# Key projections of two attentions over two batches at once

**Profiler page.** One profiled execution on the slowest core, in us unless ns is written; L12 is line 12 of the kernel. 1 busy time (PEld: TensorE's weight loads), 2 busy tenths in 40 slices (PEclk: granted clock), 3 DMA queues, 4 the chain that ended last, 5 costly groups with the idle time before them and its releaser, 6 DMA issues.

```text
span 815.7 us, 18272 instructions; the slowest of 8 cores (807.3 to 815.7 us)
## 1 busy us (share of the span) xinstructions
PE 739.7 (91%) x5769; PEld 610.3 (75%) x5769; DVE 533.4 (65%) x1404; ACT 363.9 (45%) x759; POOL 131.8 (16%) x216
## 2 busy tenths in 40 slices
PE   4998999989999899999999996988999999987675
PEld 2776899878887799997888874875677777766443
DVE  2897467698888476663434335745877777686674
ACT  2676333265656322224343433435666565653111
POOL 3210242200000122210000015620000000002330
PEclk9999899999999999999999998999999999996655
DMA  7930000000000110000000000000000000000000
GB/s 193 328 116 2 2 1 2 2 1 2 1 2 1 51 55 1 3 1 2 2 1 2 1 2 0 2 0 2 2 1 2 1 2 1 2 1 1 0 14 13
DMA packets 4228, 16.69 MB, mean 20 GB/s; under 512 B 540, under 2 KB 3165, under 8 KB 3370
## 3 DMA queue, kind: packets, MB, share of 16 engines
q1 hardware_dynamic: 3994, 15.46, 6.1%
q10 hardware_dynamic: 144, 0.08, 0.0%
HBM read 15.01 MB, written 0.52 MB: 19 GB/s over the span
## 4 chain that ended last, share of the span: by engine, by line
PE 79%; issue 7%; DVE 7%; ACT 4%; POOL 2%; DMA 0%; DVEq 0%; ACTq 0%; POOLq 0%
PE banks L1036 10%; PE banks L1048 7%; PE banks L292 6%; PE banks L214 4%; PE banks L232 4%; PE banks L714 4%; PE banks L757 3%; PE banks L218 3%; PE banks L270 3%; PE banks L221 3%; PE banks L319 2%; PE banks L315 2%; PE banks L734 2%; PE banks L1621 2%; PE banks L698 2%
## 5 line engine op out<-in xcount | busy, mean ns | idle before, releaser
L1036 PE MATMUL banks<-part_xn_t,w 128*128 128x128 f32 x768 | 103.7, 279 | 0.3 <-DVE part_h L1135 0.3
L64 POOL TENSOR_SCALAR rstd<-moments 128x1 f32<-128x1 f32 x72 | 14.3, 198 | 541.5 <-DVE moments L58 541.1
L1036 PEld LDWEIGHTS banks<-part_xn_t,w 128*128 128x128 f32 x768 | 95.1, 195 | 1.4 <-issue 1.4
L292 PE MATMUL banks<-constants,part_probs 128*77 128x128 f32 (+1 forms) x512 | 74.3, 283 | 2.1 <-DVE part_probs L509 1.9
L1048 PE MATMUL banks<-w,part_h 128*128 128x128 f32 x512 | 75.3, 280 | 0.1
L501 DVE TENSOR_REDUCE part_total<-part_probs 128x8 f32<-128x616 f32 (+1 forms) x64 | 57.2, 894 | 23.6 <-ACT part_probs L436 22.8
L292 PEld LDWEIGHTS banks<-constants,part_probs 128*77 128x77 f32 (+1 forms) x512 | 61.6, 152 | 12.7 <-issue 11.9
L1048 PEld LDWEIGHTS banks<-w,part_h 128*128 128x128 f32 x512 | 64.8, 192 | 2.0 <-issue 1.4
L436 ACT ACTIVATE part_probs<-part_probs 128x616 f32<-128x616 f32 (+1 forms) x64 | 51.2, 800 | 30.3 <-DVE part_probs L589 29.9
L927 POOL TENSOR_TENSOR r_ex<-constants,r_shifted 128x8 f32<-128x8 f32 (+1 forms) x24 | 50.0, 2081 | 80.8 <-DVE r_shifted L923 80.8
L1148 DVE SCALAR_TENSOR_TENSOR x_all<-banks,part_gates,x_all 128x128 f32<-128x128 f32 x128 | 44.4, 347 | 25.2 <-PE banks L1048 20.8
(11 more groups left out here) (224 smaller groups left out, 1519.2 us busy)
## 6 DMA issues: line engine op xcount, KB each, us to landing
w<-in_w SPq DMA_DIRECT2D x1, 3076.0 KB, 24.8
w<-in_w SPq DMA_DIRECT2D x1, 2064.0 KB, 13.6
w<-in_w SPq DMA_DIRECT2D x1, 2060.0 KB, 16.0
w<-in_w SPq DMA_DIRECT2D x1, 2049.5 KB, 30.4
w<-in_w SPq DMA_DIRECT2D x1, 2049.0 KB, 8.5
w<-in_w SPq DMA_DIRECT2D x1, 1160.0 KB, 32.3
x_all<-in_x SPq DMA_DIRECT2D x4, 128.0 KB, 8.6
out_x<-x_all SPq DMA_DIRECT2D x4, 128.0 KB, 1.8
```

The source lines that it names most:

```text
L292: last = nc.tensor.transpose(pt[part][0:height, j * 128:(j + 1) * 128], p[:, r, keys], k.ident)
L1036: last = nc.tensor.matmul(up[n % UPS][:, j * 128:(j + 1) * 128], w_in[:, col:col + 128], xn_t[b % 2][:, :], start=True, stop=True)
```

**Starting point.**

| What | us |
|---|---|
| time, median of 3 runs | 817.57 (817.08 to 818.54) |
| span of the profiled execution, slowest core | 815.7 |
| the same, all cores | 807.3 to 815.7 |
| TensorE matmul busy | 739.7 (91%) |
| VectorE busy | 533.4 (65%) |
| ScalarE busy | 363.9 (45%) |
| GpSimd busy | 131.8 (16%) |

**Computes.**

```python
x = x + _L0_xattn_ref(_layernorm(x), ctx, ...)
x = x + _L0_ffn_ref(_layernorm(x), ...)
x = x + _L1_xattn_ref(_layernorm(x), ctx, ctx, mask, ...)   # second attention
x = x + _L1_ffn_ref(_layernorm(x), ...)
x = x + _L2_xattn_ref(_layernorm(x), ctx, ...)              # tanh attention
...
# second attention
Q = (input_Q @ W_Q.T + b_Q).reshape(batch, -1, NUM_HEADS, D_K).transpose(0, 2, 1, 3)
K = (input_K @ W_K.T + b_K).reshape(batch, -1, NUM_HEADS, D_K).transpose(0, 2, 1, 3)
...
scores = jnp.einsum('bhqd,bhkd->bhqk', Q, K) / np.sqrt(D_K)
scores = jnp.where(attn_mask[:, None, :, :], -10000.0, scores)
attn = jax.nn.softmax(scores, axis=-1)
...
# tanh attention
q = x @ Wq
k, v = jnp.split(context @ Wkv, 2, axis=-1)
...
k = jnp.concatenate((nk, k), axis=-2)
q = jnp.tanh(q)
k = jnp.tanh(k)
attn = jax.nn.softmax(jnp.einsum('bhid,bhjd->bhij', q, k) * scale, axis=-1)
```

**Change tried.** In both attentions a key product takes the contexts of two neighbouring batches, 154 columns. A turn has 2 such products in place of 4 of 77 columns, so it fills the bank with as many columns as before, and it covers a quarter of the weights for two batches. The two turns in the slots of one batch make the first half of the key channels of a pair, those of the next batch the second half; the pair is begun one batch earlier than single keys were. So two key turns move to the head of the stage (it has 9 head steps, not 7), and the last two batches' slots hold none. The key tiles hold a pair each and are twice as large; the second attention's are zeroed by memsets twice as long. Evacuations keep their number and size, with other strides.

```diff
--- before.py
+++ after.py
@@ -76,13 +76,15 @@
 
 
 
-    def __init__(self, names, ahead, values, late, nb):
+    def __init__(self, names, ahead, values, late, nb, paired=()):
         everything = list(range(len(names)))
-        self.present = [[i for i in everything if (b >= 2 or i not in late[b]) and (b < nb - 1 or i not in ahead)] for b in range(nb)]
+        self.present = [[i for i in everything if (b >= 2 or i not in late[b]) and (b < nb - 1 or i not in ahead) and (b < nb - 2 or i not in paired)]
+                        for b in range(nb)]
         self.present += [[i for i in everything if i not in ahead and i not in values], [0]]
         self.count, seen = {}, [0, 0]
-        for b in range(-1, nb + 2):
-            for i in ahead if b < 0 else self.present[b]:
+        self.first = [(-2, i) for i in paired] + [(-1, i) for i in ahead]
+        for b in range(-2, nb + 2):
+            for i in [i for at, i in self.first if at == b] if b < 0 else self.present[b]:
                 self.count[(b, i)] = seen[i % 2]
                 seen[i % 2] += 1
         self.total = seen
...
@@ -115,12 +117,14 @@
                  ("k", 0), ("q", 0), ("k", 1), ("k", 2), ("q", 1), ("k", 3)]
         AT = [(0, 0), (0, 1), (0, 2), (0, 3), (1, 0), (1, 1), (1, 3), (2, 1), (2, 2), (2, 3), (3, 1), (3, 2)]
     ON_DVE = {0: ("k", "v"), 1: ("k",), 3: ()}[layer]
-    NEEDED = [{0: [("k", 0), ("q", 0)], 1: [("k", g), ("q", g)], 3: [("k", g), ("q", g // 2)]}[layer] for g in range(G)]
+    NEEDED = [{0: [("k", 0), ("q", 0)], 1: [("q", g)], 3: [("k", g), ("q", g // 2)]}[layer] for g in range(G)]
     AHEAD = [i for i, t in enumerate(TURNS) if t[0] in ("xt", "k", "q")]
     VALUES = [i for i, t in enumerate(TURNS) if t[0][0] == "v"]
     XT = TURNS.index(("xt", 0))
-    turns = Turns(TURNS, AHEAD, VALUES, ([0], [0]), NB)
+    PAIRED = [i for i, t in enumerate(TURNS) if t[0] == "k"] if layer == 1 else []
+    turns = Turns(TURNS, AHEAD, VALUES, ([0], [0]), NB, PAIRED)
     before = turns.before
+    FIRST = turns.first
     NCH = 1 if layer == 0 else HG * DH // 128
     wide = 128 if layer == 0 else z.inner
     LN = 2 if layer == 3 else 1
...
@@ -144,7 +148,7 @@
         o_t, y = [sb("o_t", [128, 8, 128])], sb("y", [S, 128])
     OT = len(o_t)
     q_t = [sb(f"q_t{i}", [128, 4 * S if layer == 0 else 8 * S]) for i in range(2)]
-    k_t = [sb(f"k_t{i}", [128, {0: 4, 1: 16, 3: 8}[layer] * NK]) for i in range(2)]
+    k_t = [sb(f"k_t{i}", [128, {0: 4, 1: 32, 3: 8}[layer] * NK]) for i in range(2)]
     v = [sb(f"v{i}", [C, 640 if layer == 0 else HEADS * DH]) for i in range(2)]
     probs = [sb(f"probs{i}", [S, 2, SL * NK]) for i in range(3 if layer == 1 else 2)]
     probs_t = sb("probs_t", [128, 2, 512])
...
@@ -207,11 +211,12 @@
         elif name == "k" and layer == 0:
             last = nc.tensor.matmul(bank[:, 0:C], wk, ctx_in, start=True, stop=True)
         elif name == "k":
-            m = 4 if layer == 1 else 2
-            keys = k.kv6[:, b, :] if layer == 3 else ctx_in
-            for j in range(m):
-                ch = m * c + j
-                last = nc.tensor.matmul(bank[:, j * NK:(j + 1) * NK], wk[:, ch * 128:(ch + 1) * 128], keys, start=True, stop=True)
+            pair, half = divmod(b + 1, 2)
+            keys = k.kv6[:, b, :] if layer == 3 else k.ctx_t[:, 2 * pair * C:2 * (pair + 1) * C]
+            n_keys = NK if layer == 3 else 2 * C
+            for j in range(2):
+                ch = 2 * c + j if layer == 3 else 4 * half + 2 * c + j
+                last = nc.tensor.matmul(bank[:, j * n_keys:(j + 1) * n_keys], wk[:, ch * 128:(ch + 1) * 128], keys, start=True, stop=True)
         elif name == "q":
             for j in range(1 if layer == 0 else 4):
                 ch = 4 * c + j
...
@@ -234,6 +239,10 @@
 
     def scores(pe, b, g, n):
         par = b % 2
+        if layer == 1:
+
+            keys_at = 2 * (b // 2) - 2 + g
+            pe.wait_ge(w_free[PAIRED[1] % 2], before(keys_at, PAIRED[1]) + 1)
         for i in map(TURNS.index, NEEDED[g]):
 
             pe.wait_ge(w_free[i % 2], before(b - 1, i) + 1)
...
@@ -252,8 +261,9 @@
 
             for c in range(SL):
                 ch = g * SL + c
+                of = 16 * par * C + ch * 2 * C
                 last = nc.tensor.matmul(score[:, c // 2, c % 2 * 2 * C:(c % 2 + 1) * 2 * C], q_t[par][:, ch * S:(ch + 1) * S],
-                                        k_t[par][:, ch * 2 * C:(ch + 1) * 2 * C], start=True, stop=True)
+                                        k_t[b // 2 % 2][:, of:of + 2 * C], start=True, stop=True)
         else:
             if layer == 3:
                 if n == 0:
...
@@ -326,7 +336,7 @@
     def tensor_head(pe, j):
         if j == 0:
             pe.wait_ge(k.loaded[phase], k.loads[phase])
-        if layer == 1 and j == 1:
+        if layer == 1 and j == 3:
 
             take(pe, 5)
             pe.wait_ge(bias_in, 1)
...
@@ -334,8 +344,8 @@
                 last = nc.tensor.matmul(k.psum[:, 5, 0:128], o_t[0][:, i, :], wo[:, i * 128:(i + 1) * 128], start=i == 0, stop=i == 7)
             last.then_inc(bias_sum, 1)
         if j >= LN + 1:
-            i = AHEAD[j - LN - 1]
-            project(0, i, before(-1, i))
+            at, i = FIRST[j - LN - 1]
+            project(at + 1, i, before(at, i))
 
     def tensor_step(pe, i):
         b, g = divmod(i, G)
...
@@ -459,12 +469,15 @@
         else:
             if b < 2:
                 dve.wait_ge(zeroed, 2)
-            four = lambda x: x.rearrange("p (j n) -> p j n", n=C)
+            pair, half = divmod(b + 1, 2)
+            ch = 4 * half + 2 * c
+            of_two = k_t[pair % 2][:, :].rearrange("p (b j r n) -> p b j r n", j=8, r=2, n=C)
             for r in range(2):
 
                 rows = slice(64 * r, 64 * r + 64)
-                block = k_t[par][rows, c * 8 * C:(c + 1) * 8 * C].rearrange("p (j r n) -> p j r n", r=2, n=C)[:, :, r, :]
-                last = nc.vector.tensor_tensor(block, four(bank[rows, 0:4 * C]), w[rows, 4104 + 4 * c:4108 + 4 * c].unsqueeze(2).to_broadcast([64, 4, C]), ALU.add)
+                block = of_two[rows, :, ch:ch + 2, r, :]
+                last = nc.vector.tensor_tensor(block, bank[rows, 0:4 * C].rearrange("p (j b n) -> p b j n", b=2, n=C),
+                                               w[rows, 4104 + ch:4106 + ch].unsqueeze(1).unsqueeze(3).to_broadcast([64, 2, 2, C]), ALU.add)
                 if r == 0:
                     last.then_inc(k_part, 1)
         last.then_inc(w_free[i % 2], 1)
...
@@ -648,13 +661,15 @@
     OUT, XT, V0, V1, OT0, OT1 = 0, 1, 2, 3, 4, 8
     LAGS = {"out": -2, "ot": -1, "v": 0}
     AHEAD = [i for i, t in enumerate(TURNS) if t[0] not in LAGS]
-    turns = Turns(TURNS, AHEAD, [V0, V1], ([OUT, OT0, OT1], [OUT]), NB)
+    PAIRED = [i for i, t in enumerate(TURNS) if t[0] == "k"]
+    turns = Turns(TURNS, AHEAD, [V0, V1], ([OUT, OT0, OT1], [OUT]), NB, PAIRED)
     before = turns.before
+    FIRST = turns.first
     n0 = NB * phase
 
     x_t = [sb(f"x_t{i}", [128, S]) for i in range(2)]
     q_t = [sb(f"q_t{i}", [128, 8, S]) for i in range(2)]
-    k_t = [sb(f"k_t{i}", [128, 8, NK]) for i in range(2)]
+    k_t = [sb(f"k_t{i}", [128, 8, 2, NK]) for i in range(2)]
     v = k.v4
     probs_t = [sb(f"probs_t{i}", [NK, 2, 512]) for i in range(2)]
     null_k = sb("null_k", [128, 1])
...
@@ -709,17 +724,27 @@
             if name == "q" and c == 0:
 
                 pe.wait_ge(w_free[XT % 2], before(b - 1, XT) + 1)
-            wt, x, m = (wk, ctx_in, C) if name == "k" else (wq, x_t[par][:, :], S)
-            for j in range(4):
-                last = nc.tensor.matmul(bank[:, j * m:(j + 1) * m], wt[:, (4 * c + j) * 128:(4 * c + j + 1) * 128], x, start=True, stop=True)
+            if name == "k":
+
+                pair, half = divmod(b + 1, 2)
+                for j in range(2):
+                    ch = 4 * half + 2 * c + j
+                    last = nc.tensor.matmul(bank[:, j * 2 * C:(j + 1) * 2 * C], wk[:, ch * 128:(ch + 1) * 128],
+                                            k.ctx_t[:, 2 * pair * C:2 * (pair + 1) * C], start=True, stop=True)
+            else:
+                for j in range(4):
+                    ch = 4 * c + j
+                    last = nc.tensor.matmul(bank[:, j * S:(j + 1) * S], wq[:, ch * 128:(ch + 1) * 128], x_t[par][:, :], start=True, stop=True)
         last.then_inc(w_full[i % 2], 1)
 
     def scores(pe, b, g, n, half):
         par = b % 2
         if half == 0:
 
-            for i in (TURNS.index(("k", g)), TURNS.index(("q", g))):
-                pe.wait_ge(w_free[i % 2], before(b - 1, i) + 1)
+            keys_at, i = 2 * (b // 2) - 2 + g, PAIRED[1]
+            pe.wait_ge(w_free[i % 2], before(keys_at, i) + 1)
+            i = TURNS.index(("q", g))
+            pe.wait_ge(w_free[i % 2], before(b - 1, i) + 1)
             if n == 0:
                 pe.wait_ge(null_keys, 2)
             if n < 2:
...
@@ -731,7 +756,7 @@
         for c in range(half * SL // 2, (half + 1) * SL // 2):
```

(26 more changed lines are left out.)

**Effect.** The edit saved 0.54% of the run time.

The changed kernel takes 814.01 us (median of 7 runs) beside 818.54 us for the kernel before in the same comparison; the ratio is 0.9946, interval 0.9933 to 0.9959, or 4.4 us less (817.6 times 0.0054), with 3.4 to 5.5 us as the interval's ends. Forecast were 8.2 us less.

What follows compares the result with a forecast made beforehand. The prediction took TensorE as what ends last in the steady part of both attentions. It summed 5.3 (tanh) + 2.6 + 0.3 (second attention) = 8.2 us less, giving 809.4 us, range 806.5 to 813.0.

Steps and rivals of the forecast that it cites:

- Price of a key turn: Both attentions: a turn of two 154-column products costs 0.53 us instead of 0.86, 0.33 us less, 16 turns a stage.
- Tanh attention, 5.3 us: Tanh stage: only TensorE is in the chain, so 16 times 0.33, or 5.3 us, comes out whole.
- Second attention, 2.6 us from the key turn ahead of the scores and 0.3 from the other: Second attention: 8 turns ahead of the scores gain 2.6 us; the others' gain mostly becomes wait for VectorE, leaving 0.3 us.
- Head of the second attention, set at zero give or take 2 us: Doubled memset leaves the normalisation's path but may hold the router; set against each other as zero, give or take 2 us.
- The prediction's way to a slower kernel: Memset and key evacuations hold VectorE, TensorE stalls 6 us, VectorE eats second attention's gain: 818.3 us; slower given 0.03.
- The case that the prediction named for a gain of the tanh stage alone: Whole kernel: if only the tanh stage gains, the time is 812.3 us; no chance of its own given.

**Why the prediction was wrong.**

**Price of a key turn: right.** A key turn fills one PSUM bank with key projections. A turn of two products of 154 columns was forecast at 0.53 us instead of 0.86, 0.33 us less. The trace has 0.53 us in the second attention; in the tanh attention the two turns of a batch went from 1.05 and 0.90 us to 0.72 and 0.58.

**Tanh attention, 5.3 us: right.** TensorE was and is busy all the time there; the period fell from 14.58 to 13.94 us and the stretch from first to last scores from 104.8 to 99.1 us, by 5.7 us. With this half of the change alone the kernel took 810.84 us, 7.1 us under the kernel before (interval 5.8 to 8.5).

**Second attention, 2.6 us from the key turn ahead of the scores and 0.3 from the other: the first step that failed.** The prediction read TensorE's 13.94 us of a 14.34 us period as the bound, and held that what stands ahead of the scores on TensorE is on the path. But VectorE's list was as late: in the kernel before, the scores of a step ended at 235.67 us and VectorE, without a pause until then, at 235.66:

```profile
234.41 1.26 PE L255 MATMUL banks<-part_k_t,part_q_t 128*128 128x154 f32 x8
234.53 0.18 DVE L58 BATCH_NORM_AGGREGATE moments<-stats 128x2 f32<-128x6 f32 x1
234.68 0.98 DVE L467 TENSOR_TENSOR part_k_t<-banks,w 64x308 f32<-64x308 f32 x2
235.77 0.86 DVE L572 TENSOR_TENSOR part_probs<-banks,mask_hi 128x308 f32<-128x308 f32 x2
```

VectorE's share was only 12.2 of 14.2 us because it stands idle, once a batch, during the output product and the scores behind it, and that product itself waits for VectorE's key evacuation. In the changed kernel the output product (2.02 us), the scores (1.07 us) and VectorE's unbroken list (from 203.72 to 214.50 us of the span, 10.8 us) make 13.9 us, and some 0.4 us of hand-overs make the loop 14.2. The key projection is not in that loop. So TensorE's work in a period (one batch) fell from 13.62 to 12.93 us and the period stayed at 14.23; four periods in a row took 57.20 us before and 57.24 after. With VectorE's second mask pass cut to 4 columns in both kernels, 1.2 to 1.3 us of its work in a batch, the gain came out: the same four periods took 54.43 us before and 53.14 after. What the second attention did gain, 2.1 us from first to last scores, came another way: the batch before the last holds no key evacuations now, and its period is 12.12 us. That the stage as a whole came within 0.8 us of its forecast is luck.

**Head of the second attention, set at zero give or take 2 us: the second step that failed.** The head is the stage's first steps, put between the last steps of the experts stage ahead; GpSimd zeroes the key tiles there with a memset. The prediction named the danger, that a longer memset may hold the router (the small operations that weigh the experts), and set it against the gain of taking the memset off the normalisation's path. The memset did leave that path, but the block is by far the larger: a 128 x 8 operation of VectorE in the router took 3.58 us instead of 0.23, and the distance from a fixed transpose of the stage ahead to the first scores grew from 23.0 to 25.4 us, beyond the 2 us that were allowed. With the same zeros written in 16 short pieces well ahead, the operation took 0.23 us, the distance 22.1 us, and the kernel 808.22 us (ratio 0.9888, 0.9867 to 0.9909), which is below the forecast of 809.4. The long memset is the main cause of the missing gain: it cost 3.3 us of the path by the trace. The prediction's way to a slower kernel had both failed steps in it, the memset that holds VectorE and the chain of VectorE that eats the second attention's gain, but with some 6 us of stalls of TensorE and a chance of 0.03 for a slower kernel; the three stalls in the trace are 1.50, 0.47 and 1.09 us. The two more key evacuations, which it counted with the memset, cost nothing that shows: they are still there at 22.1 us.

**Sum.** On the path of core 0 the tanh attention gave 5.7 us, the second attention 2.1, and its head took 2.4, so that 5.4 us were left, somewhat less than the tanh attention's gain alone, where 8.2 were forecast. The measured gain is 4.4 us (3.4 to 5.5), and 814.01 us lies above the range's end of 813.0. The case that the prediction named for a gain of the tanh stage alone, 812.3 us, was the nearest to what happened.

**What stays open.** The time is that of the slowest of eight cores, and the cores differ. In the profile of the changed kernel the second attention took 100.3 to 100.4 us from first to last scores on five cores but 101.9 to 102.0 on cores 4, 5 and 6, so that these gained only some 0.5 us of its 2.1. On core 4 the granted clock was 0.52 and then 0.63 between 184 and 188 us, near 0.50, the lower of its two levels, after 4 us in which TensorE had been busy for 2.0; on core 0 it stayed at 1.00 although TensorE was busy for only 0.03 of the 2 us from 184 on. Between 180 and 200 us the clock was 0.91 on 7 of the 24 cores profiled with the new second attention and a full load on VectorE, and 1.00 on all 32 with the old second attention or with VectorE relieved. Whether the new idle time of TensorE brings this about was not tried.

The two halves alone were timed at 7.1 and 1.1 us less, together 8.2, and both at once at 4.4. Averaged over all cores and over the runs that the ratios use, the spans are 812.0 us before, 807.1 with the tanh half, 811.5 with the other, 807.4 with both and 803.2 with the memset cut up, so by the mean of the cores the two halves give 4.9 and 0.5 us and both give 4.6. How far the slowest core lies above the mean differs from kernel to kernel (4.0 us before, 1.9 with the tanh half alone, 3.9 with both). The stages behind, which the change does not touch, take 316.0 us on some cores of the changed kernel and 320.7 on others, where the granted clock between 780 and 800 us was 0.76 and 0.50. Why a core falls on one side or the other was not tried.

**What to carry to other kernels.**

Fewer and wider products are worth their time where TensorE is the only one that never waits, as in the tanh attention here (0.65 us of a 14.58 us period). Where its product waits for another engine's evacuation once a period, add up the loop through that engine, not the busy shares, and compare at which microsecond both lists reach the hand-over. A busy share of 86% (VectorE's 12.24 of 14.23 us) is no slack if its idle time lies inside the loop. And a memset on GpSimd is not free because GpSimd is idle: look at what VectorE runs beside it. Here 16 pieces of 0.35 us, written 20 to 40 us earlier, cost nothing that shows; whether short pieces or the other place would have done alone was not tried.

**What the runs showed of the hardware.**

During the 4.25 us of two memsets on GpSimd (2.15 us each, back to back) VectorE ran a reduction and a reciprocal at their usual 0.16 us, but the scalar multiplication (128 x 8, SBUF to SBUF) that began 0.70 us after the first memset came to its end only when the second had ended: 3.58 us instead of 0.23. In the kernel before, with memsets of 1.13 us, it was 1.52 us, also until the end of the second. So memsets of 1.9 times the length held the operation 2.4 times as long, and in neither kernel did VectorE get a turn between the two.

The Trainium skill's page "SBUF — State Buffer", section "Who interferes with whom", says that GpSimd and VectorE share a pair of ports as an exclusive lock, that `tensor_scalar` can be in a mode that needs it while `tensor_reduce` never is, and that the loser blocks for the whole instruction. This trace agrees on which operations are held (3.58 us against 0.16 us); it differs in that the wait lasted through two instructions of GpSimd.
